# A transformer chain on one core: the rope opening gets own buffers and V in halves, the quantised FFN computes its scales earlier, and the GQA context outputs are split by bank

## The chip, the cores and the metric

The kernel runs on one core of a Trainium2 chip. The metric is the device time of one execution in microseconds (us); the lower the better. The engines are TensorE (PE in the profile; its weight loads are PEld), VectorE (DVE), ScalarE (ACT), GpSimd (POOL) and SyncE (SP), which issues the DMAs. Each engine runs its own list of instructions in the order written; semaphores tie the lists together.

## The reference, cut to what matters

Eight stages follow on one another over x of shape 8 x 128 x 256 (1024 tokens of 256 features), each with a layernorm and a residual:

```python
x = x + L0_xattn(layernorm(x), ctx, pos)   # rope attention, 32 heads of 8
x = x + L0_ffn(layernorm(x))               # routed experts and a shared one
x = x + L1_xattn(layernorm(x), ctx, mask)  # GQA, 16 heads of 128 on 8 key/value heads
x = x + L1_ffn(layernorm(x))               # quantised (block-wise fp8) gated FFN
x = x + L2_xattn(layernorm(x), ctx, pos)   # rope attention
x = x + L2_ffn(layernorm(x))               # gated FFN
x = x + L3_xattn(layernorm(x), ctx, pos)   # rope attention
x = x + L3_ffn(layernorm(x))               # routed experts in groups
```

In the rope attention, queries and keys are rotated by angles of their positions before the product, and softmax(q k / sqrt(8)) v is projected by Wout. In the quantised FFN, inputs, weights and the hidden `silu(gate) * up` are rounded in blocks of 32 to fp8 with a scale of max|block| / 448 each.

## The kernel before, in words

Activations stay in SBUF with features on partitions. Every fp32 product runs as three matmuls on split operands (`product`, L368 to L370: high x high, high x low, low x high); ACT makes the high part by a copy and DVE or POOL the low part by a subtraction. PSUM is eight banks of 512 floats (`PS`). The order of every engine's work is written out by hand, and the waits on semaphores (`wait_ge`) set what runs beside what.

**A rope stage** (functions `rope` in each engine's block, three times) has an opening and a loop. In the opening PE turns x (`ln_forward`), and the layernorm of each half u of the tokens goes through DVE (`stats`, `norm`: L1541 to L1547), ACT (`normed`: L698), PE (`ln_back`: L1034), ACT (`normed_hi`: L739) and DVE (`normed_lo`: L1554). Eight rotations t = 0 to 7 (`rotate`) make keys (t = 0, 1, 4, 5) and queries (2, 3, 6, 7): PE multiplies, DVE takes the products with cosine and sine (`rot_mul`: L1529, L1530), POOL adds them (`add`: L520), ACT copies the high part (`rot_hi`: L730), POOL or DVE subtracts the low part (`rest`: L525; `rot_rest`: L1535), and SP writes the two parts to DRAM and reads them back in the layout of the heads (`write`, `read`). PE also makes the values V (24 matmuls into banks 4 to 7) and ACT copies them out (L764). The products of rotations 0, 1, 4 and 5 lie in `rot_a` and `rot_b`, which for them are the same memory as the probabilities `pT`. Between the pieces PE runs eight filler matmuls (`busy`: L1073).

The loop then runs over 32 units of 8 heads: POOL masks the keys (`masked`: L535), PE makes the scores (`score`: L1109, two matmuls a unit), DVE takes the row maxima (L1591), PE turns them (L1117), ACT copies them into row 96 to 99 of the queries (`max_row`: L775), PE makes the transposed scores (`score_t`: L1126, eight matmuls), ACT the probabilities (`probs`: L783), and PE weighs the values (L1139) and turns the outputs (L1147). Rows 96 to 99 of the masked keys are constants (`own_heads`: L723). Rotations 6 and 7 use banks 5 and 6, which V also uses, and run inside the first units:

```python
if i in (0, 2):
    rotate(6 + i // 2)
```

Ahead of its loop ACT waits for all four low parts of the keys (`act.wait_ge(rp_klo, 4 * (a + 1))`), since `pT` is the memory of rotations 4 and 5.

**The GQA stage** (`gqa`) runs over eight key/value heads. For each: scores (L1391), mask and softmax on DVE and ACT, the output projection of the head before, q, k and v of the head after, turned probabilities (L1408), context outputs in banks 4 to 7 (L1414), their high part by ACT (L975) and low part by DVE (L1856), each for a half of two banks. DVE also quantises one chunk of the next stage's weights in each head, ahead of those low parts (`mx_front`: L347 to L356); POOL scales the probabilities (`norm`: L638), splits weights (L625) and rounds (`mx_round`: L360 to L363). The scores of the next head are written into the same banks 4 to 7.

**The quantised FFN** (`ffn` with `mx`) runs over eight chunks of 128 hidden features, each in two halves u. DVE's order for chunk c is

```python
gate_tok(c, 0); quant_tok(c, 0); gate_tok(c, 1)
if c: g_rest(c - 1, 0); g_rest(c - 1, 1)
quant_tok(c, 1)
```

where `gate_tok` (L1734) multiplies silu by the up part, `quant_tok` is six steps of `quant_blocks` (maximum L332, scale L334, reciprocal L335, division L337, exponent mask L338, rounding constant L339), and `g_rest` (L1748) is a low part. POOL adds and subtracts the constant and multiplies by the scale (`rounded`: L360 to L363) and splits weights (L571). PE's `g_turn(c, u)` (L1229) turns the rounded half into the bank that `gate_tok(c + 1, u)` has read, `down` multiplies, and `ab_tok(c + 1, u)` makes gate and up of the next chunk.

Of the kernel before, what the change touches and what calls it, by code (L numbers as in the profile page):

```python
# [32 lines left out]
T = B * S  # L33
# [16 lines left out]
UNITS = 4 * B  # L50
WARM = 8
# [17 lines left out]
def build(nc, x_t, ctx_t, pos_rows, mask_row, mask_col, rope_w, rope_b, router_w, ffn_w0, ffn_w1,  # L69
# [6 lines left out]
    with ExitStack() as ctx:  # L76
# [69 lines left out]
        f(FSZ - 8 * FW - 2048 - 12 * T - RW)  # L146
# [6 lines left out]
        rot_ab = [pT.rearrange("p v h t -> p (v h t)").rearrange("p (s a t) -> p s a t", s=2, a=2),  # L153
# [110 lines left out]

        def wait_x(eng, p, u):

            if p == 0:
                eng.wait_ge(s_x[u], 16)
            else:
                eng.wait_ge(x_out, 2 * (p - 1) + u + 1)  # L270
# [57 lines left out]
        def quant_blocks(dve, step, src, ta, tb, s):  # L328
# [6 lines left out]
            step(dve.reciprocal(rc, sc))  # L335
            blocks, over = scaled(ta, s[:, 2])
# [174 lines left out]
        def _(pool):  # L511
            def rope(a, p):
# [36 lines left out]
                add(4)  # L549
                rest(4)  # L550
                masked(UNITS * a + 2)
                add(5)
                rest(5)
                for i in range(3, UNITS):
                    masked(UNITS * a + i)
                    if i in (3, 5):
                        add(6 + i // 5)
# [64 lines left out]
            def gqa():  # L622
# [23 lines left out]
                def head(g, s, first=False, qkv=True, o=True):  # L646
                    if o and not first:
                        split_o(g + 1, 1 - s)
                    norm(g)
# [28 lines left out]
        def _(act):  # L678
# [42 lines left out]
            def rope(a, p):  # L721
# [20 lines left out]
                own_heads(0)  # L742
                own_heads(1)
# [10 lines left out]
                own_heads(2)  # L754
                own_heads(3)
                rot_hi(2)
                normed(p, 1)
                rot_hi(3)
                normed_hi(1)
                rot_hi(4)  # L760
                rot_hi(5)
                act.wait_ge(v_mm, a + 1)
                for n in range(4):
                    act.activation(v_heads[:, 2 * n:2 * n + 2, :, 0:8].rearrange("p b h d -> p (b h) d"),  # L764
# [31 lines left out]
                act.wait_ge(rp_klo, 4 * (a + 1))  # L796
                w0, n0 = UNITS * a, 16 * a
                for i in range(UNITS + 1):
# [10 lines left out]
                    if i in (3, 5):  # L809
                        rot_hi(6 + i // 5)  # L810
# [116 lines left out]
            def gqa(p):  # L927
# [26 lines left out]
                def head(g, s, i, first=False, qkv=True, o=True):  # L954
# [18 lines left out]
                    for u in range(2):  # L973
                        act.wait_ge(l_av, 2 * g + u + 1)
                        act.activation(  # L975
                            lo_hi_t[:, :, half(u)].rearrange("p h (b t) -> p b h t", b=4),
                            PS[:, 4 + 2 * u:6 + 2 * u, :].rearrange("p a (b h t) -> p (a b) h t", b=2, h=2),
# [32 lines left out]
        def _(pe):  # L1010
# [35 lines left out]
            def rope(a, p):  # L1046
# [3 lines left out]
                def rotate(t):  # L1050
# [3 lines left out]
                    if t == 6:  # L1054
                        pe.wait_ge(v_ev, 4 * (a + 1))
# [904 lines left out]
```

## Time and profile before

| what | us |
|---|---|
| median of three runs (1293.5 to 1293.9) | 1293.79 |
| profiled execution: its own time | 1294.52 |
| profiled execution: span from first to last instruction | 1292.7 |

The profile is of one execution. Each row has the engine's busy time or the start and length of an instruction, in microseconds from the span's start; "idle before <- releaser" is the time in which the engine waited and the instruction that ended it. The three rope stages begin at about 0, 711 and 925 us, GQA at 342, the quantised FFN at 570; their line numbers are those of the kernel before.

### The profile page before, as it was taken

To read this page: it belongs to the slowest core of one execution; us is meant where nothing else is said; L and a number is where in the kernel's file an instruction comes from. 1 tells how busy PE (TensorE), PEld (TensorE's weight loads), DVE (VectorE), ACT (ScalarE), POOL (GpSimd) and SP (SyncE) were. 2 spreads that over 40 slices of the span, in tenths; PEclk is the share of its full clock that TensorE was granted. 3 is DMA by queue.
4 is the path that set the end of the run, shared out by engine and by line. 5 is a ranking of instruction groups with operands and counts; after the bars stand their busy time and mean duration, and the time that the engine had idled before them with its cause. 6 is when DMAs were issued, how large, how long until landed. Compare 5 with 4: busy or idle time off the path is not lost.

```text
span 1292.7 us, 19493 instructions
## 1 busy us (share of the span) xinstructions
PE 1132.4 (88%) x7164; PEld 912.6 (71%) x7164; DVE 698.0 (54%) x1156; ACT 568.4 (44%) x1032; POOL 660.7 (51%) x453
## 2 busy tenths in 40 slices
PE   3799889999699999955786789989879988999997
PEld 3577668888577887845775667767657766888886
DVE  4565633323558878888775656554545664333223
ACT  4367543333443444322222457743336754333333
POOL 1577224666425354344776567414266722666664
PEclk8899989999889999977888899989989999999999
DMA  3740013343201011010000451021073002333332
GB/s 110 194 117 2 26 36 102 109 106 110 90 21 65 33 33 45 1 37 0 1 1 1 139 163 26 2 94 41 17 205 105 2 26 55 110 107 108 106 109 78
DMA packets 42025, 88.32 MB, mean 68 GB/s; under 512 B 6976, under 2 KB 14144, under 8 KB 41696
## 3 DMA queue, kind: packets, MB, share of 16 engines
q1 hardware_dynamic: 41952, 87.33, 23.4%
q8 instruction: 48, 0.79, 0.3%
q14 instruction: 25, 0.20, 0.1%
HBM read 73.55 MB, written 13.76 MB: 68 GB/s over the span
## 4 chain that ended last, share of the span: by engine, by line
PE 72%; DVE 15%; POOL 5%; ACT 4%; issue 3%; DMA 0%; POOLq 0%; SPq 0%; DVEq 0%; ACTq 0%
PE PS L368 17%; PE PS L370 16%; PE PS L369 16%; PE PS L1126 7%; PE PS L1139 4%; PE PS L1109 4%; PE PS L1391 2%; PE PS L1147 2%; PE PS L1117 2%; POOL AR L535 1%; POOL AF L520 1%; PE PS L1364 1%; DVE AF L337 1%; DVE AF L1734 1%; DVE st L1476 1%
## 5 line engine op out<-in xcount | busy, mean ns | idle before, releaser
L368 PE MATMUL PS<-h_hi_t,AR 128*128 128x512 f32 x560 | 225.0, 402 | 15.7 <-ACT AF L764 8.9
L369 PE MATMUL PS<-h_lo_t,AR 128*128 128x512 f32 x560 | 222.3, 397 | 0.0
L370 PE MATMUL PS<-h_hi_t,AR 128*128 128x512 f32 x560 | 222.1, 397 | 0.0
L571 POOL TENSOR_TENSOR AR<-AF,AR 128x256 fp32r<-128x256 f32 (+1 forms) x122 | 128.3, 1052 | 182.3 <-ACT AR L836 148.2
L1728 DVE TENSOR_TENSOR AF<-AF,PS 128x512 f32<-128x512 f32 x98 | 67.4, 688 | 269.3 <-ACT AF L851 269.1
L535 POOL TENSOR_TENSOR AR<-AF,col 96x1024 fp32r<-96x1024 f32 x96 | 184.4, 1922 | 54.3 <-PE PS L1126 54.2
L578 POOL TENSOR_TENSOR AF<-AF 128x512 f32<-128x512 f32 x78 | 129.8, 1665 | 133.1 <-DVE AF L1728 133.1
L851 ACT ACTIVATE AF<-PS 128x512 f32<-128x512 f32 x106 | 63.4, 598 | 255.1 <-PE PS L370 255.0
L1591 DVE TENSOR_REDUCE AF<-PS 128x8 f32<-128x1024 f32 x96 | 117.5, 1224 | 90.8 <-PE PS L1109 90.8
L368 PEld LDWEIGHTS PS<-h_hi_t,AR 128*128 128x128 f32 x560 | 107.6, 192 | 42.4 <-ACT AF L764 10.4
L368 PE MATMUL PS<-AR 128*128 128x512 f32 x308 | 128.4, 417 | 7.5 <-POOL AR L571 4.9
L783 ACT ACTIVATE AF<-PS 128x512 f32<-128x512 f32 x192 | 104.2, 594 | 55.5 <-PE PS L1126 55.5
L370 PEld LDWEIGHTS PS<-h_hi_t,AR 128*128 128x128 f32 x560 | 107.7, 192 | 23.5
L369 PEld LDWEIGHTS PS<-h_lo_t,AR 128*128 128x128 f32 x560 | 107.8, 192 | 22.2
L370 PE MATMUL PS<-AR 128*128 128x512 f32 x308 | 122.8, 399 | 0.0
L369 PE MATMUL PS<-AR 128*128 128x512 f32 x308 | 122.5, 398 | 0.0
L1126 PE MATMUL PS<-AR 100*128 100x128 f32 x768 | 105.6, 280 | 1.6 <-ACT AR L775 1.6
L1126 PEld LDWEIGHTS PS<-AR 100*128 100x128 f32 x768 | 93.1, 191 | 12.2 <-ACT AR L775 12.0
L368 PEld LDWEIGHTS PS<-AR 128*128 128x128 f32 x308 | 59.1, 192 | 30.0 <-issue 11.1
L1748 DVE TENSOR_TENSOR AR<-AF,AR 128x512 fp32r<-128x512 f32 x106 | 76.1, 718 | 4.9 <-ACT AR L863 4.9
L370 PEld LDWEIGHTS PS<-AR 128*128 128x128 f32 x308 | 59.2, 192 | 13.1
L1109 PE MATMUL PS<-AR 96*128 96x512 f32 x192 | 67.1, 431 | 1.2 <-DVE AF L1591 1.2
(214 smaller groups left out, 2076.5 us busy)
## 6 DMA issues: line engine op xcount, KB each, us to landing
AF<-in_ffn_w SPq DMA_DIRECT2D x53, 256.0 KB, 4.0
AF<-cw_tab SPq DMA_DIRECT2D x52, 256.0 KB, 4.0
turned<-AF SPq DMA_DIRECT2D x24, 512.0 KB, 4.8
AF<-turned SPq DMA_DIRECT2D x36, 256.0 KB, 4.4
AR<-turned SPq DMA_DIRECT2D x36, 256.0 KB, 4.5
AF<-in_ffn_w SPq DMA_DIRECT2D x53, 128.0 KB, 2.0
AF<-in_gqa_w SPq DMA_DIRECT2D x8, 640.0 KB, 4.9
AF<-in_ffn_w SPq DMA_DIRECT2D x8, 384.0 KB, 3.1
```

Source lines behind the costliest of these rows:

```text
L368: pe.matmul(dst, wh, mh, start=start and i == 0, stop=False)
L369: pe.matmul(dst, wh, ml, start=False, stop=False)
L370: last = pe.matmul(dst, wl, mh, start=False, stop=stop and i == len(sides) - 1)
L535: pool.tensor_tensor(k_msk[0:96, w % 4], K_all[0:96, GL * c + 2 * v:GL * c + 2 * v + 2, b * S:b * S + S] .unsqueeze(2).to_broadcast(shape) ...
L571: pool.tensor_tensor(w_lo_t[:, s, part], src, f32(w_hi_t[:, s, part]), ALU.subtract).then_inc(lo, 1)
L578: pool.tensor_tensor(g_t[:, u, :], g_t[:, u, :], cw_t[:, s, half(u)], ALU.mult).then_inc(g_cw, 1)
L783: act.activation(pT[:, w % 2, 4 * g:4 * g + 4].rearrange("p h t -> p (h t)"), PS[:, 2 + g, :], ACT.Exp, scale=HD ** -0.5).then_inc(at_exp, 1)
L1109: mm = pe.matmul(PS[:, g, :], q_aug[0:96, GL * c + 2 * v + g, b * S:b * S + S], k_msk[0:96, w_ % 4, g].rearrange("p j t -> p (j t)"), star ...
L1126: mm = pe.matmul(PS[:, 2 + g, j * P:j * P + P], k_msk[0:100, w_ % 4, g, j, :], q_aug[0:100, GL * c + 2 * v + g, b * S:b * S + S], start=Tr ...
L1591: dve.tensor_reduce(row_max[:, w % 2, :], PS[:, 0:2, :].rearrange("p a (h t) -> p (a h) t", t=S), AX_X, ALU.max).then_inc(at_mx, 1)
L1728: dve.tensor_tensor(dst[:, u, :], sil_t[:, u, :], PS[:, 5 + 2 * u, :], ALU.mult).then_inc(gm, 1)
L1748: dve.tensor_tensor(g_lo_t[:, u, :], PS[:, 4 + 2 * u, :] if mx else g_t[:, u, :], f32(g_hi_t[:, u, :]), ALU.subtract).then_inc(g_lo, 1)
```

## The change

It touches three places. In the rope openings, rotations 0, 1, 4 and 5 get a buffer of their own (`rot_first`) instead of `pT`; the second half's layernorm (`norm(1)`, `normed(p, 1)`, `ln_back(p, [1])`, `normed_hi(1)`) is ordered ahead of rotation 4 on every engine; V is made in two halves (`values(0)`, `values(1)`), the first ahead of rotation 5; rotation 6 comes ahead of the loop and waits for three of the four copies of V; rotation 7 comes in unit 1; the high parts of rotations 4 and 5 move into ACT's loop, and POOL's order follows them; `own_heads` fills the constant rows once and again only where GQA has overwritten one slot. In the quantised FFN the three steps of the scales become a function of their own, and DVE's order changes. In GQA the context outputs' high and low parts are taken bank by bank, with semaphores to match, and POOL scales the probabilities ahead of the weight split.

```diff
@@ line 48: top @@
+OWN_SLOTS = [range(4), [0], []]
+OWN_MADE = [4, 5, 5]
@@ line 143: buffers of build @@
-f(FSZ - 8 * FW - 2048 - 12 * T - RW)
+rot_first = f(2048)
+f(FSZ - 8 * FW - 4096 - 12 * T - RW)
...
-rot_ab = [pT.rearrange("p v h t -> p (v h t)").rearrange("p (s a t) -> p s a t", s=2, a=2),
+rot_ab = [rot_first.rearrange("p (s a t) -> p s a t", s=2, a=2),
@@ line 262: build @@
+def quarter(x):
+return slice(x * 2 * S, (x + 1) * 2 * S)
@@ line 325: build, beside quant_blocks @@
-def quant_blocks(dve, step, src, ta, tb, s):
+def block_scales(dve, step, src, s):
@@ line 333: build, quant_blocks @@
+def quant_blocks(dve, step, src, ta, tb, s):
@@ line 547: gpsimd, rope @@
     masked(UNITS * a)
     masked(UNITS * a + 1)
     add(4)
+    masked(UNITS * a + 2)
     rest(4)
-    masked(UNITS * a + 2)
     add(5)
+    masked(UNITS * a + 3)
     rest(5)
-    for i in range(3, UNITS):
+    for i in range(4, UNITS):
         masked(UNITS * a + i)
-        if i in (3, 5):
-            add(6 + i // 5)
+        if i in (4, 5):
+            add(2 + i)
 def ffn(fi, p):
     n, cb = FFN_CHUNKS[fi], CHUNK_BASE[fi]
@@ line 644: gpsimd, gqa @@
                     qw_s[:, s]).then_inc(qw_r, 1)
     def head(g, s, first=False, qkv=True, o=True):
+        norm(g)
         if o and not first:
             split_o(g + 1, 1 - s)
-        norm(g)
         if qkv:
             split_qk(g + 2, s)
         mx_round(g, s)
@@ line 739: scalar, rope @@
         act.activation(h_hi_t[:, :, half(u)], PS[:, 4 + 2 * u:6 + 2 * u, :], ACT.Copy).then_inc(h_hi, 1)
     root(0)
-    own_heads(0)
-    own_heads(1)
+    for n in OWN_SLOTS[a]:
+        own_heads(n)
     if p == 0:
         act.wait_ge(rw_in, 32)
         act.activation(rw_hi_t[:, 0:4 * D], rw_raw[:, 0:4 * D], ACT.Copy)
@@ line 751: scalar, rope @@
     rot_hi(1)
     root(1)
     act.activation(exp_seed[:], col[:, 6:7], ACT.Exp)
-    own_heads(2)
-    own_heads(3)
+    normed(p, 1)
     rot_hi(2)
-    normed(p, 1)
+    normed_hi(1)
     rot_hi(3)
-    normed_hi(1)
-    rot_hi(4)
-    rot_hi(5)
-    act.wait_ge(v_mm, a + 1)
     for n in range(4):
+        act.wait_ge(v_mm, 2 * a + 1 + n // 2)
         act.activation(v_heads[:, 2 * n:2 * n + 2, :, 0:8].rearrange("p b h d -> p (b h) d"),
                        PS[:, 4 + n, :].rearrange("p (h d) -> p h d", d=HD),
                        ACT.Copy).then_inc(v_ev, 1)
@@ line 793: scalar, rope @@
-    act.wait_ge(rp_klo, 4 * (a + 1))
@@ line 806: scalar, rope @@
-        if i in (3, 5):
-            rot_hi(6 + i // 5)
+        if i in (1, 2, 4, 6):
+            rot_hi(4 + (1, 2, 4, 6).index(i))
@@ line 970: scalar, gqa, head @@
-        for u in range(2):
-            act.wait_ge(l_av, 2 * g + u + 1)
+        for x in range(4):
+            act.wait_ge(l_av, 4 * g + x + 1)
...
-                lo_hi_t[:, :, half(u)].rearrange("p h (b t) -> p b h t", b=4),
-                PS[:, 4 + 2 * u:6 + 2 * u, :].rearrange("p a (b h t) -> p (a b) h t", b=2, h=2),
+                lo_hi_t[:, :, quarter(x)].rearrange("p h (b t) -> p b h t", b=2),
+                PS[:, 4 + x, :].rearrange("p (b h t) -> p b h t", b=2, h=2),
@@ line 1052: tensor, rope, rotate @@
-            pe.wait_ge(v_ev, 4 * (a + 1))
+            pe.wait_ge(v_ev, 4 * a + 3)
@@ line 1090: tensor, rope @@
     busy(WARM, 0)
     rotate(2)
     rotate(3)
+    ln_back(p, [1])
     rotate(4)
+    def values(u):
+        wv = w(1536, D)
+        for b in range(4 * u, 4 * u + 4):
+            c = slice(b * S, b * S + S)
+            mm = product(pe, PS[:, 4 + b // 2, (b % 2) * D:(b % 2) * D + D],
+                         [(ctx_hi[:, c], ctx_lo[:, c], *wv)])
+        mm.then_inc(v_mm, 1)
+    values(0)
     rotate(5)
-    ln_back(p, [1])
     pe.wait_ge(h_lo, 2 * p + 2)
-    wv = w(1536, D)
-    for b in range(B):
-        c = slice(b * S, b * S + S)
-        mm = product(pe, PS[:, 4 + b // 2, (b % 2) * D:(b % 2) * D + D],
-                     [(ctx_hi[:, c], ctx_lo[:, c], *wv)])
-    mm.then_inc(v_mm, 1)
+    values(1)
+    rotate(6)
     def score(w_):
         b, c, v = unit(w_)
@@ line 1161: tensor, rope, loop over units @@
-            pe.wait_ge(k_one, 4 * (a + 1))
+            pe.wait_ge(k_one, OWN_MADE[a])
@@ line 1179: tensor, rope, loop over units @@
-        if i in (0, 2):
-            rotate(6 + i // 2)
+        if i == 1:
+            rotate(7)
@@ line 1369: tensor, gqa, out @@
-            pe.wait_ge(l_olo, 2 * g + u + 1)
+            pe.wait_ge(l_olo, 4 * g + 2 * u + 2)
@@ line 1382: tensor, gqa, head: scores @@
-            if not first:
-                pe.wait_ge(l_olo, 2 * g - 1 + u)
...
+                if b % 2 == 0 and not first:
+                    pe.wait_ge(l_olo, 4 * g - 3 + 2 * u + b // 2)
@@ line 1413: tensor, gqa, head: outputs @@
-            mm.then_inc(l_av, 1)
+                if b % 2 == 1:
+                    mm.then_inc(l_av, 1)
@@ line 1506: vector, layernorm @@
-            quant_blocks(dve, link, h_tok[:, NT * u:NT * u + NT, :].rearrange("p t d -> p (t d)"),
-                         *hq_tmp[u], qs[:, u]).then_inc(h_fr, 1)
+            src = h_tok[:, NT * u:NT * u + NT, :].rearrange("p t d -> p (t d)")
+            block_scales(dve, link, src, qs[:, u])
+            quant_blocks(dve, link, src, *hq_tmp[u], qs[:, u]).then_inc(h_fr, 1)
@@ line 1572: vector, rope @@
     normed_lo(0)
     stats(p, 1)
     rot_mul(2)
+    norm(1)
     rot_rest(2)
     rot_mul(3)
-    norm(1)
+    normed_lo(1)
     rot_rest(3)
     rot_mul(4)
-    normed_lo(1)
     rot_mul(5)
     if p == 0:
         dve.wait_ge(s_act0, 2)
@@ line 1624: vector, rope, loop over units @@
-        if i in (4, 6):
-            rot_rest(4 + i // 2)
+        if i in (5, 7):
+            rot_rest(6 + i // 7)
@@ line 1735: vector, ffn @@
+    def scales_tok(c, u):
+        dve.wait_ge(gm, 2 * (cb + c) + u + 1)
+        block_scales(dve, link, q_sets[c % 2][1][:, u, :], qs_by[:, 2 * (c % 2) + u])
...
-        dve.wait_ge(gm, 2 * (cb + c) + u + 1)
@@ line 1752: vector, ffn, mx @@
     if mx:
         for c in range(n):
             gate_tok(c, 0)
-            quant_tok(c, 0)
+            scales_tok(c, 0)
             gate_tok(c, 1)
             if c:
                 g_rest(c - 1, 0)
+            quant_tok(c, 0)
+            if c:
                 g_rest(c - 1, 1)
+            scales_tok(c, 1)
             quant_tok(c, 1)
         g_rest(n - 1, 0)
         g_rest(n - 1, 1)
@@ line 1851: vector, gqa, head @@
-        for u in range(2):
-            dve.wait_ge(l_ohi, 2 * g + u + 1)
+        for x in range(4):
+            dve.wait_ge(l_ohi, 4 * g + x + 1)
...
-                lo_lo_t[:, :, half(u)].rearrange("p h (b t) -> p b h t", b=4),
-                PS[:, 4 + 2 * u:6 + 2 * u, :].rearrange("p a (b h t) -> p (a b) h t", b=2, h=2),
-                f32(lo_hi_t[:, :, half(u)]).rearrange("p h (b t) -> p b h t", b=4),
+                lo_lo_t[:, :, quarter(x)].rearrange("p h (b t) -> p b h t", b=2),
+                PS[:, 4 + x, :].rearrange("p (b h t) -> p b h t", b=2, h=2),
+                f32(lo_hi_t[:, :, quarter(x)]).rearrange("p h (b t) -> p b h t", b=2),
```

## Rows read from the trace of the kernel before

**Rows 1.** The page, part 4: the chain that ended last, by engine.
```profile
PE 72%; DVE 15%; POOL 5%; ACT 4%; issue 3%; DMA 0%; POOLq 0%; SPq 0%; DVEq 0%; ACTq 0%
```

**Rows 2.** Timeline of PE, second rope opening: start, length, line, tiles [idle before].
```profile
723.49 0.39 PE L368 MATMUL PS<-h_hi_t,AR 128*128 128x512 f32 x1
...
734.28 1.07 PE L1034 MATMUL PS<-ident,h_tok 128*128 128x128 f32 x8 [0.88 <-ACT h_tok L698]
...
737.85 0.58 PE L368 MATMUL PS<-AR,ctx_hi 128*128 128x256 f32 x1 [2.50 <-DVE h_lo_t L1554]
...
743.14 0.91 PE L1109 MATMUL PS<-AR 96*128 96x512 f32 x2
...
746.23 0.50 PE L368 MATMUL PS<-h_hi_t,AR 128*128 128x512 f32 x1 [2.18 <-ACT AF L764]
...
766.56 0.71 PE L1109 MATMUL PS<-AR 96*128 96x512 f32 x2
```

**Rows 3.** Stretches: PE, PEld, DVE, ACT, POOL busy, granted clock, DMA share, GB/s.
```profile
723.00:737.00 14.00, 10.21 (x47) 7.71 (x45) 9.24 (x21) 6.98 (x10) 7.69 (x5) 0.99 0.69 201
737.80:743.10 5.30, 5.25 (x24) 5.25 (x25) 1.20 (x2) 0.63 (x1) 4.56 (x4) 0.50 0.69 184
```

**Rows 4.** Timeline of DVE in the first and second rope opening.
```profile
26.74 0.16 DVE L1543 SCALAR_TENSOR_TENSOR shift<-mv,rstd 128x2 f32<-128x2 f32 x1
...
726.44 0.69 DVE L1529 TENSOR_TENSOR AF<-PS,cos_t 128x512 f32<-128x512 f32 x1 [1.92 <-PE PS L370]
...
731.80 1.27 DVE L1543 SCALAR_TENSOR_TENSOR shift<-mv,rstd 128x2 f32<-128x2 f32 x1
```

**Rows 5.** Instructions by line and shape, 712 to 830 us: count, busy, mean ns.
```profile
L535 POOL TENSOR_TENSOR AR<-AF,col 96x1024 fp32r<-96x1024 f32 x32 | 61.5, 1922 | 18.1 <-PE PS L1126 18.1
L1591 DVE TENSOR_REDUCE AF<-PS 128x8 f32<-128x1024 f32 x31 | 38.0, 1224 | 31.6 <-PE PS L1109 31.6
...
L1126 PE MATMUL PS<-AR 100*128 100x128 f32 x232 | 31.9, 280 | 0.5 <-ACT AR L775 0.5
...
L520 POOL TENSOR_TENSOR AF<-AF 128x512 f32<-128x512 f32 x8 | 10.2, 1278 | 16.6 <-DVE AF L1530 16.6
...
L730 ACT ACTIVATE AF<-AF 128x512 fp32r<-128x512 f32 x8 | 5.0, 630 | 8.0 <-POOL AF L520 8.0
```

**Rows 6.** Timeline of PE in the first and third rope opening.
```profile
33.25 0.63 PE L368 MATMUL PS<-h_hi_t,AR 128*128 128x512 f32 x1
...
76.29 0.71 PE L1109 MATMUL PS<-AR 96*128 96x512 f32 x2
...
936.62 0.47 PE L368 MATMUL PS<-h_hi_t,AR 128*128 128x512 f32 x1 [0.62 <-DVE h_lo_t L1554]
...
980.69 0.71 PE L1109 MATMUL PS<-AR 96*128 96x512 f32 x2
```

**Rows 7.** Timeline of ACT, first rope opening.
```profile
21.17 1.99 ACT L723 ACTIVATE AR<-col 4x1024 fp32r<-4x1024 f32 x2
```

**Rows 8.** Timelines of PE and DVE around a GQA head's end.
```profile
465.43 3.84 PE L1391 MATMUL PS<-AF 128*128 128x128 f32 x32 [1.13 <-DVE AR L1856]
...
464.16 2.46 DVE L1856 TENSOR_TENSOR AR<-PS,AR 128x1024 fp32r<-128x1024 f32 x2
```

**Rows 9.** Timeline of DVE in the quantised FFN.
```profile
608.89 0.69 DVE L1734 TENSOR_TENSOR AF<-AF,PS 128x512 f32<-128x512 f32 x1 [0.96 <-ACT AF L848]
...
647.35 0.69 DVE L337 TENSOR_TENSOR AF<-AF 128x512 f32<-128x512 f32 x1
...
650.81 1.44 DVE L337 TENSOR_TENSOR AF<-AF 128x512 f32<-128x512 f32 x1
652.29 1.15 DVE L338 TENSOR_SCALAR AF<-AF 128x512 int32<-128x512 int32 x1
...
658.69 0.69 DVE L1748 TENSOR_TENSOR AR<-PS,AR 128x512 fp32r<-128x512 f32 x1 [3.59 <-ACT AR L863]
...
687.99 0.69 DVE L1734 TENSOR_TENSOR AF<-AF,PS 128x512 f32<-128x512 f32 x1
```

## The prediction

> **What bounds the kernel now.** I read the chain that ended last first: PE holds 72% of it and DVE 15% [rows 1], so the three edits can only pay where PE stands still or where PE's clock falls because it stood still. Then I read the timeline of PE in the second rope opening [rows 2]. Rotation 2 starts at 723.49; PE idles 0.88 us ahead of the second half's transposes, 2.50 us ahead of V, then waits 2.18 us for the copies of V before rotation 6; the sixth unit past the start (score 6) begins only at 766.56, and from there the loop runs with PE never idle. So the time at which score 6 starts is what the opening hands to the loop, and I measure the opening by it. The stretches show the second cost [rows 3]: up to 737 us the granted clock is 0.99, while V runs it is 0.50, the lower of the two levels (1.2 GHz against 2.4), right after those idle times; 24 V matmuls take 5.25 us there.
>
> In GQA the reader is to see that PE waits 1.13 us ahead of each head's scores, that the wait ends with the first low part, and that DVE enters that low part at 464.16 with no idle time shown: it comes from `mx_front`, so DVE and not ACT's copy is late [rows 8]. In the quantised FFN DVE's first gate of chunk 1 starts at 608.89 and that of chunk 7 at 687.99, 13.18 us a chunk; in each, DVE idles 3.59 us until ACT has split the second half [rows 9].
>
> **Rope opening, step by step (second stage).** Rotations 2 and 3 follow on each other: 12 matmuls to 726.44, where DVE starts on them [rows 4], 2.8 us each back to back, to 729.2. DVE is done with `rot_mul(2)` at 727.7 and now does `norm(1)` at once instead of behind `rot_rest(2)` and `rot_mul(3)`. The small `shift` step in it takes 1.27 us where an add on POOL runs beside it and 0.16 us where none does [rows 4]; here add 2 runs beside it, so the shift is there at 729.1. ACT normalises two tiles (1.0) and PE turns them at 730.2 to 731.3 instead of 734.28 to 735.35 (1.07, [rows 2]). PE idles 1.0 us for it, the only idle time above 0.8 until score 0. Then rotation 4 (6 matmuls, 1.4), half of V, rotation 5 (1.4), half of V. V is priced between 5.25 us (clock as before) and half of that; I take half, 2.6, since the long idle ahead of it is gone, and keep the other for the range. The high and low part of the second half (1.0 and 1.2) are there at 733.9, before the second half of V asks for them at 735.4. V ends at 737.0. Rotation 6 waits for the third copy: two copies of 128x512 at about 0.6, one started after V's end and one behind it, so 737.8 to 740.6. Score 0 starts at 740.6 instead of 743.14, but with rotation 6 behind it.
>
> From there the low parts set the pace. Row maxima (1.22), the turn and copy, `score_t` (1.1 for its eight matmuls) and two probabilities lead to `rot_hi(4)` at 746.0 (0.63) [rows 5]. Behind it in POOL's order stand rest 4 (1.28), add 5 (1.28), masked 3 (1.92): 750.4. Rest 5 waits for `rot_hi(5)`, which is behind the probabilities of unit 1: 751.05. Then rest 5, masked 4, add 6, masked 5, add 7, masked 6: three times 1.28 and three times 1.92, 9.6 us, to 760.6 [rows 5]. Each score waits for its mask, so score 6 starts at 760.6 instead of 766.56: 6.0 us. PE alone would be there at 757.5; POOL's new queue gives back 3.1 us, and behind the waiting rests stand the masks, for which PE waits. SP's queue keeps its order: the write and read of rotation 2 move 0.9 us later, their landing stays just ahead of score 0, and the parts of the second half are wanted only in unit 16, 25 us later.
>
> From rotation 2 to score 6 that is 37.1 us. In the third stage rotation 2 starts at 936.62, so score 6 comes at 973.8 instead of 980.69: 6.9. In the first stage `own_heads` runs four times instead of twice at 21.17, with ACT not idle before or after it and the split of the rope weights behind it [rows 7]: two more cost 1.99 us, and the two taken out later were in nobody's way. Rotation 2 starts at 35.25 instead of 33.25, score 6 at 72.3 instead of 76.29 [rows 6]: 4.0. Sum of the three: 16.9 us. With V and rotation 6 at the low clock each opening loses about 2.3 us again.
>
> **GQA.** DVE's first piece is now one bank, 128x512 at 0.69 as in [rows 4], instead of 1.23 (half of 2.46, [rows 8]); the scores of that bank start some 0.5 us earlier, and the second piece is done before the second bank is asked for (0.9 us of scores each). Seven heads follow a head: 3.5 us. Bounds: nothing, if ACT's four copies instead of two make the later banks late, and 7 x 1.13 = 7.9 if the whole wait went; DVE's arrival excludes more than 0.5 a head. The probabilities scaled ahead of the weight split change nothing: PE is still at its matmuls when they are wanted.
>
> **Quantised FFN.** The second gate no longer stands behind three steps of the first half, and the DVE wait of 3.59 us gets those steps to fill it. Without that wait DVE needs 13.18 - 3.59 = 9.6 us a chunk. But the three steps of the second half now run while POOL rounds the first half. The division takes 0.69 us with POOL idle and 1.44 beside it, the mask 1.15 beside it [rows 9]; a POOL step takes 1.28 [rows 5]. I add 0.75 for each of three steps, 2.2 us, and 0.6 for a shorter wait that stays until the first half is split: 12.4 a chunk, 0.8 less than now. Six chunks give 4.7. In chunk 0 the steps had run under a wait for silu; now they come after it, some 2.8 us beside the weight split on POOL, less the 0.96 us that DVE idled ahead of chunk 1 [rows 9]: 1.8 lost. Together 2.9, say 3. Bounds: 10.5 a chunk if the second half's steps meet no POOL step (6 x 2.7 - 1.8 = 14 gained), and 13.5 if a scale step is blocked as well (3.7 lost).
>
> The Trainium skill, page "SBUF — State Buffer", section "Who interferes with whom", says that a VectorE instruction with two SBUF inputs and a GpSimd instruction that reads SBUF shut each other out for a whole instruction. The trace agrees with 0.16 against 1.27 us for the shift and 0.69 against 1.44 for the division. By that rule taken to its end, each of the eight exposed steps of a chunk would wait for a whole POOL step, which is rival (e).
>
> **The sum.** 16.9 + 3.5 + 3 = 23.4. The profiled execution took 1294.52, so 1271.1; the median of the runs shown is 0.7 lower, which gives 1270.4 us.
>
> **Rivals.** (a) The clock stays low in V and rotation 6. For it: PE still idles 1.0 us and then 0.8 us ahead, and it was low after such gaps before. Against it: before, 0.88 and 2.50 us came within 4 us. Price 3 x 2.3 = 6.9: 1277. (b) The FFN gains nothing or loses up to 3.7, because POOL is nearly always busy there and DVE's steps meet it: price 3 to 6.7, about 1275 to 1277. Against it: the 3.59 us are real idle time. (c) The FFN's steps fall into POOL's gaps and its chunk reaches 10.5 us: 11 more, 1259. (d) (a) and (b) together: 1283. (e) Slower than before: in the FFN, DVE's eight exposed steps and POOL's run strictly in turn. A chunk has eight POOL steps of 1.28 or less, near 9.6 us, and DVE's 9.6; one after the other that is 19 us, 6 more a chunk, 36 lost: 1310. It decides from a chunk of 17 us on (21 us lost over six chunks and 1.8 in the first). Against it: the maxima, gates and low parts take the same 0.69 us with POOL busy, so most of the work overlaps. (f) The openings gain nothing because score 6 is set by a transfer: reads landing 2 us later than I put them cost 2 us per opening, not all: 1276; nothing in [rows 2] waits for a DMA.
>
> **Chances.** Forecast (1266 to 1273) 0.45; (a) or (f) 0.2; (b) 0.15; (d) 0.05; (c) 0.1; (e) 0.03; no change that can be told 0.02. About 0.2%, 2.6 us, is what a measurement of this kernel can tell from no change. Faster 0.95, same 0.02, slower 0.03. The range reaches to (c) and (d): 1260 to 1283 leaves out (e), no change and the outer half of (c) and (d).
>
> **What would show it.** In the changed trace: score 6 about 37 us behind rotation 2 in each opening; the first rotation 2 some 2 us later than now; a granted clock above 0.9 while V runs; POOL without idle time from rest 5 to masked 6, and PE idle ahead of scores 3 to 6 only; in GQA a wait of about 0.6 instead of 1.13 us ahead of the scores; in the FFN a chunk of 12.4 us, with DVE's idle time gone and its second division near 1.4 us instead of 0.69. Wrong would make it: V at 0.50 again, masks that come later than I put them, or FFN chunks of 13 us and more.

## The result, and the profile after

The changed kernel takes 1290.15 us, the median of 20 runs (1284.85 to 1294.07), against 1293.59 us of the kernel before in the same sessions (20 runs): a ratio of 0.9973, 95% interval 0.9962 to 0.9983. It is faster by 3.5 us, where 23 were forecast. The profiled execution took 1289.83 us, its span is 1288.0.

To see where the time went I cut both traces at PE's first layer-norm transposes of each stage. Differences are after minus before, in us:

| stretch | before | after | difference | forecast |
|---|---|---|---|---|
| start to first transposes | 17.57 | 19.76 | +2.2 | – |
| first rope stage | 134.08 | 136.63 | +2.6 | -4.0 |
| first FFN | 190.44 | 191.17 | +0.7 | 0 |
| GQA | 226.70 | 223.07 | -3.6 | -3.5 |
| quantised FFN | 142.60 | 137.41 | -5.2 | -3 |
| second rope stage | 130.53 | 131.07 | +0.5 | -6.0 |
| FFN behind it | 83.25 | 82.46 | -0.8 | 0 |
| third rope stage | 130.87 | 129.77 | -1.1 | -6.9 |
| last FFN | 236.69 | 236.69 | 0.0 | 0 |

GQA and the quantised FFN gave what was forecast or more. The three openings, which were to give 16.9 us, together cost 2.0.

The 2.2 us at the start are no part of the change. The first rotations run in the same order in both kernels, but at different granted clocks. PE in the profiled execution of after, then in that of a kernel whose start is as in after (the rope part alone, below); columns are start, length, line, tiles:

```profile
15.67 0.63 PE L378 MATMUL PS<-ctx_lo,AR 128*128 128x512 f32 x1
```
```profile
14.98 0.39 PE L372 MATMUL PS<-ctx_lo,AR 128*128 128x512 f32 x1
```

The same matmul takes 0.63 us at the lower level and 0.39 at the upper; the twelve of the first rotations make 1.8 of the 2.2 us. Over the profiles of all the kernels below this part takes 17.3 to 20.1 us, with the old rope opening (17.3 and 19.7) as with the new. GQA has such a part too: unchanged, it took 226.7 us in the profile of before and 223.9 in that of the rope part alone; changed, 222.9 to 223.1 in some profiles and 220.1 to 220.6 in others. At like clock the change gives 3.3 to 3.8 either way.

The second opening of after on PE, which answers to [rows 2]:

```profile
719.48 0.47 PE L377 MATMUL PS<-h_hi_t,AR 128*128 128x512 f32 x1 [0.62 <-DVE h_lo_t L1567]
...
726.37 1.06 PE L1039 MATMUL PS<-ident,h_tok 128*128 128x128 f32 x8 [1.20 <-ACT h_tok L708]
...
733.77 0.50 PE L377 MATMUL PS<-h_hi_t,AR 128*128 128x512 f32 x1 [0.69 <-ACT AF L770]
...
738.10 0.70 PE L1120 MATMUL PS<-AR 96*128 96x512 f32 x2 [1.32 <-issue]
740.21 1.19 PE L1120 MATMUL PS<-AR 96*128 96x512 f32 x2 [1.41 <-DVE AF L1604]
...
742.29 1.97 PE L1137 MATMUL PS<-AR 100*128 100x128 f32 x8 [0.46 <-ACT AR L781]
744.06 0.73 PE L377 MATMUL PS<-h_hi_t,AR 128*128 128x512 f32 x1
...
749.29 0.71 PE L1120 MATMUL PS<-AR 96*128 96x512 f32 x2
...
756.34 1.19 PE L1120 MATMUL PS<-AR 96*128 96x512 f32 x2 [1.75 <-issue]
...
763.42 0.71 PE L1120 MATMUL PS<-AR 96*128 96x512 f32 x2
```

These are rotation 2, the transposes of the second half, rotation 6, score 0, score 1, `score_t` 0, rotation 7, score 2, score 4 and score 6. Up to rotation 6 it runs as the prediction has it: the idle time ahead of V is gone. From score 0 on there are four waits of 0.4 us and more, and behind the first two everything is slow: score 1 already takes 1.19 us for score 0's 0.70, `score_t` takes 1.97 us for its eight matmuls, where eight in a row at the upper clock take 1.11 (280 ns each, overlapped, [rows 5]), and rotation 7 lasts from 744.06 to 749.29, 5.2 us for a rotation of 2.8. The granted clock (the last but two of the columns), which answers to [rows 3]:

```profile
720.50:737.00 16.50, 14.39 (x77) 11.74 (x75) 11.23 (x20) 7.06 (x12) 10.01 (x7) 1.00 0.79 210
...
741.00:750.00 9.00, 8.54 (x27) 6.41 (x25) 1.49 (x2) 2.09 (x4) 4.36 (x3) 0.53 0.45 129
...
756.00:760.00 4.00, 3.66 (x27) 2.45 (x28) 1.25 (x2) 0.37 (x1) 4.00 (x4) 0.57 0.50 152
```

V now runs at the full clock, 24 matmuls at 0.12 us apart; the stretch at 1.2 GHz has moved from V to rotation 7 and comes again after the wait for score 4. That wait is POOL's. Timeline of POOL, then of ACT, in the same stretch:

```profile
745.50 1.27 POOL L534 TENSOR_TENSOR AF<-AF 128x512 fp32r<-128x512 f32 x1 [8.15 <-ACT AF L740]
...
747.96 1.90 POOL L544 TENSOR_TENSOR AR<-AF,col 96x1024 fp32r<-96x1024 f32 x1
753.11 1.27 POOL L534 TENSOR_TENSOR AF<-AF 128x512 fp32r<-128x512 f32 x1 [3.25 <-ACT AF L740]
754.34 1.90 POOL L544 TENSOR_TENSOR AR<-AF,col 96x1024 fp32r<-96x1024 f32 x1
```
```profile
744.30 0.60 ACT L789 ACTIVATE AF<-PS 128x512 f32<-128x512 f32 x1 [0.26 <-PE PS L1137]
744.79 0.63 ACT L740 ACTIVATE AF<-AF 128x512 fp32r<-128x512 f32 x1
...
752.40 0.63 ACT L740 ACTIVATE AF<-AF 128x512 fp32r<-128x512 f32 x1
```

POOL stands still for 8.15 us ahead of rest 4 and for 3.25 ahead of rest 5, each time until ACT's `rot_hi` (L740), which stands behind the probabilities (L789) in ACT's loop. Mask 4 stands behind rest 5 and ends at 756.24; score 4 starts at 756.34.

GQA's low part on DVE and the scores behind it on PE, for [rows 8]; and DVE in the quantised FFN, for [rows 9]:

```profile
468.15 2.48 DVE L1875 TENSOR_TENSOR AR<-PS,AR 128x512 fp32r<-128x512 f32 x4
...
468.88 3.84 PE L1402 MATMUL PS<-AF 128*128 128x128 f32 x32 [0.59 <-DVE AR L1875]
```
```profile
637.40 0.68 DVE L1747 TENSOR_TENSOR AF<-AF,PS 128x512 f32<-128x512 f32 x1
...
640.95 0.69 DVE L1764 TENSOR_TENSOR AR<-PS,AR 128x512 fp32r<-128x512 f32 x1 [0.94 <-ACT AR L868]
...
646.00 1.56 DVE L346 TENSOR_TENSOR AF<-AF 128x512 f32<-128x512 f32 x1
...
649.55 0.67 DVE L1747 TENSOR_TENSOR AF<-AF,PS 128x512 f32<-128x512 f32 x1
```

GQA's wait fell from 1.13 to 0.59 us (over the seven heads from 1.12 to 1.22 before to 0.59 to 0.68). The FFN chunk shown takes 649.55 - 637.40 = 12.15 us; over the six chunks from the first gate of chunk 1 (612.30) to that of chunk 7 (686.06) the mean is 12.29, for 13.18 before. DVE's wait is 0.94 for 3.59, and the division beside POOL takes 1.56.

Ratios leave out runs more than 1.5% above the fastest of their kernel; below these are three of the twelve with idle matmuls, and the profile of that kernel is of one of them (1299.59 us).

### The profile page after: what moved, and what is told of

The parts are those of the page before. It is cut to its first block, busy times and chain, and to the rows that moved or that the text cites. A ratio compares the mean times of both kernels' runs of the same rounds, so it can differ in the third digit from the quotient of the medians.

```text
span 1288.0 us, 19541 instructions
## 1 busy us (share of the span) xinstructions
PE 1135.0 (88%) x7164; PEld 911.8 (71%) x7164; DVE 719.3 (56%) x1172; ACT 564.5 (44%) x1041; POOL 663.7 (52%) x453
## 4 chain that ended last, share of the span: by engine, by line
PE 74%; DVE 14%; ACT 5%; POOL 3%; issue 3%; DMA 0%; POOLq 0%; DVEq 0%; SPq 0%; ACTq 0%
PE PS L377 17%; PE PS L379 16%; PE PS L378 16%; PE PS L1137 7%; PE PS L1150 4%; PE PS L1120 4%; PE PS L1402 2%; PE PS L1158 2%; PE PS L1128 2%; DVE AF L346 1%; PE PS L1375 1%; ACT h_tok L708 1%; DVE AR L1764 1%; DVE AF L347 1%; DVE st L1488 1%
## 5 line engine op out<-in xcount | busy, mean ns | idle before, releaser
L588 POOL TENSOR_TENSOR AF<-AF 128x512 f32<-128x512 f32 x78 | 129.7, 1663 | 133.4 <-DVE AF L1741 133.4
L1604 DVE TENSOR_REDUCE AF<-PS 128x8 f32<-128x1024 f32 x96 | 117.5, 1224 | 115.9 <-PE PS L1120 115.9
L789 ACT ACTIVATE AF<-PS 128x512 f32<-128x512 f32 x192 | 104.7, 596 | 61.6 <-PE PS L1137 60.5
L379 PE MATMUL PS<-AR 128*128 128x512 f32 x308 | 122.0, 396 | 0.0
L378 PE MATMUL PS<-AR 128*128 128x512 f32 x308 | 121.9, 396 | 0.0
L1137 PE MATMUL PS<-AR 100*128 100x128 f32 x768 | 108.3, 285 | 4.1 <-ACT AR L781 4.1
L1137 PEld LDWEIGHTS PS<-AR 100*128 100x128 f32 x768 | 95.7, 196 | 15.7 <-ACT AR L781 15.7
```

Source lines behind the costliest of these rows:

```text
L378: pe.matmul(dst, wh, ml, start=False, stop=False)
L379: last = pe.matmul(dst, wl, mh, start=False, stop=stop and i == len(sides) - 1)
L588: pool.tensor_tensor(g_t[:, u, :], g_t[:, u, :], cw_t[:, s, half(u)], ALU.mult).then_inc(g_cw, 1)
L789: act.activation(pT[:, w % 2, 4 * g:4 * g + 4].rearrange("p h t -> p (h t)"), PS[:, 2 + g, :], ACT.Exp, scale=HD ** -0.5).then_inc(at_exp, 1)
L1137: mm = pe.matmul(PS[:, 2 + g, j * P:j * P + P], k_msk[0:100, w_ % 4, g, j, :], q_aug[0:100, GL * c + 2 * v + g, b * S:b * S + S], start=Tr ...
L1604: dve.tensor_reduce(row_max[:, w % 2, :], PS[:, 0:2, :].rearrange("p a (h t) -> p (a h) t", t=S), AX_X, ALU.max).then_inc(at_mx, 1)
```

## The experiments

Two theories. **Clock**: with rotation 6 ahead of the loop, PE has nothing to do beside the first row maximum, falls to 1.2 GHz, and runs two score steps and rotation 7 at half pace. **Queue**: `rot_hi(4)` and `rot_hi(5)`, put behind the probabilities, hold POOL's rests and with them masks 3 and 4. Lengths "score 0 to 6" are of the second opening: before 23.4, forecast 20.0, after 25.3. They hang on where the clock happens to fall: with the same rope opening it is 23.4, 23.5 and 25.5 us in three profiles of the old one, and 25.3 and 23.1 in two of the new. Differences of 2 us in that column show nothing. Ratios are to the kernel before, timed beside each, with the 95% interval.

| kernel | median us | ratio | score 0 to 6 | rope stages in the profile |
|---|---|---|---|---|
| rope part alone | 1303.65 | 1.0082 (1.0058 to 1.0106) | 23.1 | 136.5, 129.1, 132.1 |
| GQA and FFN alone | 1283.16 | 0.9923 (0.9902 to 0.9944) | 23.5 | 133.0, 130.0, 129.2 |
| FFN alone | 1286.35 | 0.9944 (0.9924 to 0.9964) | 25.5 | 134.1, 129.9, 129.1 |
| after, idle matmuls | 1289.33 | 0.9942 (0.9917 to 0.9966) | 22.9 | 139.6, 133.6, 135.6 |
| after, `rot_hi` early | 1279.13 | 0.9882 (0.9859 to 0.9906) | 21.4 | 133.4, 127.2, 127.1 |
| after, rotation 7 early | 1296.68 | 1.0013 (0.9992 to 1.0034) | 25.2 | 137.9, 137.0, 129.3 |
| both | 1263.51 | 0.9761 (0.9743 to 0.9779) | 15.8 | 131.9, 121.5, 122.0 |
| `rot_hi` early, rotations 6, 7 back | 1278.19 | 0.9870 (0.9856 to 0.9885) | 21.7 | 133.0, 127.3, 128.4 |
| both, late constants | 1260.75 | 0.9754 (0.9734 to 0.9774) | 15.8 | 127.3, 121.2, 122.6 |
| that, `own_heads` two and two | 1260.27 | 0.9735 (0.9718 to 0.9752) | 15.8 | 128.4, 121.5, 121.7 |
| that, read 2 first | 1262.49 | 0.9752 (0.9735 to 0.9768) | 16.9 | 126.8, 121.2, 121.9 |
| that, norm and V as before | 1285.46 | 0.9934 (0.9919 to 0.9950) | 16.9 | 133.8, 130.7, 129.1 |

The three lines that begin with "that" change the kernel with late constants.

**The rope part alone** (the diff without its hunks in `quant_blocks`, `gate_tok`, `head` and the GQA loops):

> The kernel before with the change's part in the rope stages alone. The prediction's sum gives -16.9 us for it (a ratio of 0.987). The clock theory (TensorE runs short of work after rotation 6, falls to its lower granted clock, and rotation 7 and two score steps run at half pace) and the queue theory (GpSimd waits for rot_hi(4), which stands behind probs in ScalarE's loop, with the masks behind it) both expect +2 to +5 us: the first opening +4 to +5, the other two -1 to +1 each; a ratio of 1.001 to 1.004.

It is slower by 0.8%, some 10 us, more than either theory said; its runs go from 1294 to 1307 us, and the longer they are the lower their granted clock (0.944 down to 0.934). The profiled one is the shortest of them; its three rope stages differ from before by +2.4, -1.4 and +1.2 us, and the first by less than the 4 to 5 us that were expected. So the rope part loses, by an amount that hangs on the clock.

**GQA and FFN alone** (the other hunks), and **the FFN alone**:

> The kernel before with the change's parts in the GQA stage and the quantised FFN, the rope stages as before. If the stages add up as the two profiles have them: -8.5 to -9.5 us (a ratio of 0.993), more than the whole change gave. If the rope part had carried any of the gain, less than the whole change: a ratio of 0.997 or more.

> The kernel before with the quantised FFN's part of the change alone. By the two profiles the quantised FFN stage took 5.0 us less and GQA 3.8: here -5 us, a ratio of 0.996, and the difference to the run with both parts is GQA's. The prediction had -3 (0.998). If the FFN's gain is not its own but hangs on GQA's or rope's changes, 0.999 to 1.000.

As expected: 10 us for both, 7 for the FFN alone (interval 5 to 10). In the profile its stage takes 137.09 us against 142.60. The intervals of the two overlap, so GQA's share rests on its stage, 226.68 us without its part and 220.17 with it (2.8 of that is the clock, see above).

**Idle matmuls** (`busy(n, 2)` five times ahead of score 0, six times behind it, twice behind the first turn):

```diff
 if i < UNITS:
     score(w0 + i)
+if i == 0:
+    busy(6, 2)
```

> The changed kernel with 13 idle matmuls in each rope opening (5 ahead of score 0, 6 behind it, 2 behind the first turn of the row maxima) whose product nobody reads. Clock theory: the granted clock stays near 1.0 from rotation 6 to score 3, rotation 7 takes about 2.8 us for 5.1, score 3 starts 2 to 4 us sooner after ln_back, and the kernel gains 6 to 12 us over the three openings (a ratio to before of 0.989 to 0.993), less where the fillers delay the next step. Queue theory alone: the wait ahead of score 4 grows by what the earlier steps gain, and the time stays within 2 us of the changed kernel's.

PE in the second opening, scores 3 and 4, and two stretches:

```profile
748.67 0.72 PE L1120 MATMUL PS<-AR 96*128 96x512 f32 x2 [0.62 <-POOL AR L544]
...
752.54 0.70 PE L1120 MATMUL PS<-AR 96*128 96x512 f32 x2 [1.32 <-issue]
```
```profile
737.00:753.40 16.40, 14.43 (x103) 10.41 (x102) 7.32 (x9) 5.97 (x12) 9.46 (x7) 1.00 0.64 184
753.40:773.80 20.40, 20.40 (x141) 15.02 (x141) 9.81 (x13) 9.21 (x19) 12.79 (x8) 0.50 0.50 144
```

In this execution the first half of the clock theory holds: the clock stays up, and score 3 comes 40.0 us behind the first layer-norm transposes for 43.6. Then PE waits for POOL's masks at scores 3 and 4, and runs 20.4 us at 1.2 GHz inside the loop: here the fall was moved, not cured. The runs go from 1276 us (mean granted clock 0.959) to 1303 (0.936); no trace of a short one is kept, so that these lack the second stretch is not shown. The interval of the ratio touches that of the changed kernel, so a gain is not shown either.

**`rot_hi` early**:

```diff
-if i in (1, 2, 4, 6):
-    rot_hi(4 + (1, 2, 4, 6).index(i))
+if i in (4, 6):
+    rot_hi(4 + i // 2)
 # and ahead of the loop:
+rot_hi(4)
+rot_hi(5)
```

> The changed kernel with rot_hi(4) and rot_hi(5) put back ahead of ScalarE's loop over the units. Queue theory: GpSimd's idle time ahead of rest(4) (8.15 us in the second opening) falls under 2 us, the wait of 1.75 us ahead of score 4 goes, and each opening gains 2 to 3 us (a ratio to before of 0.990 to 0.993). Clock theory alone: rotation 7 stays at half clock at about 5 us, score 3 starts where it did, and the kernel gains under 3 us in all.

PE (score 0, rotation 7, scores 2, 4, 6), then POOL (rests 4 and 5, mask 4):

```profile
734.94 0.70 PE L1122 MATMUL PS<-AR 96*128 96x512 f32 x2 [1.35 <-issue]
...
740.90 0.73 PE L377 MATMUL PS<-h_hi_t,AR 128*128 128x512 f32 x1
...
746.12 0.67 PE L1122 MATMUL PS<-AR 96*128 96x512 f32 x2
...
750.83 0.67 PE L1122 MATMUL PS<-AR 96*128 96x512 f32 x2
...
756.36 0.71 PE L1122 MATMUL PS<-AR 96*128 96x512 f32 x2
```
```profile
734.07 1.27 POOL L534 TENSOR_TENSOR AF<-AF 128x512 fp32r<-128x512 f32 x1
...
738.37 1.27 POOL L534 TENSOR_TENSOR AF<-AF 128x512 fp32r<-128x512 f32 x1
741.18 1.90 POOL L544 TENSOR_TENSOR AR<-AF,col 96x1024 fp32r<-96x1024 f32 x1 [1.54 <-PE PS L1139]
```

The queue theory's numbers came out, somewhat larger: POOL no longer waits for ACT, score 4 has no wait, the rope stages take 3.2, 3.8 and 2.7 us less than after. Rotation 7 still takes 5.2 us, so this is the queue alone, with what hung on it: the second fall of the clock, which came behind the wait for score 4, is gone too (granted clock 1.00 from 750 to 757 us).

**Rotation 7 early**, alone and together with `rot_hi` early:

```diff
 if i < UNITS:
     score(w0 + i)
+if i == 0:
+    rotate(7)
...
-if i == 1:
-    rotate(7)
 # DVE: rot_mul(6) ahead of its loop, and in it
-if i in (0, 2):
-    rot_mul(6 + i // 2)
+if i == 1:
+    rot_mul(7)
```

> The changed kernel with rotation 7 moved up between score 0 and score 1, where TensorE waits 1.41 us for VectorE's first row maximum, with rot_mul(6) ahead of that maximum; ScalarE's order stays. Clock theory: TensorE has work of its own there, the stretch at 1.2 GHz between score 0 and score 3 goes or shrinks, score 3 comes 3 to 5 us sooner after the first layer-norm transposes than the 43.6 us of the changed kernel, and 6 to 10 us of the three openings are gained (a ratio to before of 0.990 to 0.993), with the wait ahead of score 4 still there. Queue theory: score 3 comes sooner, but score 4 waits by so much longer for its mask, and the kernel gains under 3 us (a ratio of 0.995 to 0.997).

> Both at once: rotation 7 between score 0 and score 1, and rot_hi(4) and rot_hi(5) ahead of ScalarE's loop. If clock and queue are two causes, their gains add up: 11 us of the queue and 6 us or more of the clock, a ratio to before of 0.980 to 0.984. If the queue alone counts, it is the 0.988 of the run with rot_hi early. If the stretch at 1.2 GHz only moves into the loop, as it did with idle matmuls, between 0.988 and 1.000 with a wide scatter.

Alone it is 0.4% slower than the changed kernel, where the clock theory expected a gain and the queue theory a smaller one: both missed. PE's score 3, and the stretch that begins there:

```profile
747.49 1.22 PE L1120 MATMUL PS<-AR 96*128 96x512 f32 x2 [2.92 <-POOL AR L544]
```
```profile
747.00:774.30 27.30, 26.81 (x175) 19.32 (x176) 10.03 (x14) 11.36 (x23) 17.30 (x11) 0.50 0.58 157
```

PE reaches score 3 sooner, waits 2.92 us for the mask that stands behind rest 4, and the clock is at 1.2 GHz for the next 27.3 us: the fall now follows the queue's wait. Together the two gain far more than their sum, and more than the 0.980 to 0.984 that was expected of two separate causes. Over the changed kernel's 0.9973, early `rot_hi` gave -0.009 and early rotation 7 +0.004; both give -0.021, about 27 us. The second opening on PE, of the kernel that has both and the late constants (score 0, rotation 7, scores 1, 3, 6):

```profile
725.30 0.71 PE L1122 MATMUL PS<-AR 96*128 96x512 f32 x2 [0.94 <-issue]
725.85 0.40 PE L377 MATMUL PS<-h_hi_t,AR 128*128 128x512 f32 x1
...
728.59 0.63 PE L1122 MATMUL PS<-AR 96*128 96x512 f32 x2
...
733.20 0.68 PE L1122 MATMUL PS<-AR 96*128 96x512 f32 x2
...
741.09 0.71 PE L1122 MATMUL PS<-AR 96*128 96x512 f32 x2
```
```profile
725.00:742.00 17.00, 15.90 (x151) 11.85 (x154) 11.22 (x14) 9.72 (x20) 16.04 (x11) 1.00 0.65 177
```

Rotation 7 takes 2.7 us in the gap, the clock is 1.00 throughout, and score 6 comes 15.8 us behind score 0.

**Rotations 6 and 7 back** behind scores 0 and 2, with `rot_hi` early:

> rot_hi(4) and rot_hi(5) ahead of ScalarE's loop, and rotations 6 and 7 back in TensorE's loop behind score 0 and score 2, where the kernel before has them; V by halves and the new norm order stay. Clock theory: rotation 6 covers the wait for the first row maximum again, rotation 7 runs at 2.4 GHz, but TensorE stands idle 2.8 us longer ahead of score 0, which waits for the read of rotation 2: about the time of the run with rot_hi early, 0.986 to 0.990. If moving rotation 6 out of the loop was worth its 2.8 us, three times 2 to 3 us slower than that run: 0.993 to 0.995.

The same time as `rot_hi` early within the intervals. Score 0 now waits 4.91 us:

```profile
731.75 1.19 PE L1121 MATMUL PS<-AR 96*128 96x512 f32 x2 [4.91 <-issue]
```

So rotation 6 ahead of score 0 by itself gained nothing: it fills a wait there and opens one behind score 0. The comparison is not clean, since behind the 4.91 us rotation 6 begins at the lower clock and takes 4.4 us (732.74 to 737.16) for 2.8.

**Late constants.** With both, the first opening still took 20.5 us from score 0 to 6. `rot_mul(6)` stood behind the cast of `mcol`.

```diff
-if p == 0:              # ahead of the loop
-    ... wr_lo, mcol
+                        # the same five lines behind the loop, ahead of residual(0)
```

> Rotation 7 and rot_hi early together, and in the first opening VectorE's two small steps for the routing (wr_lo, and the cast of mcol, which took 4.33 us beside GpSimd) put behind its loop, since rot_mul(6) stands behind them there. If that order alone keeps the first opening from the gain of the other two: score 0 to score 6 falls from 20.4 to about 16 us in the first stage, 3 to 5 us gained, a ratio to before near 0.972. If own_heads or the transfers set it: no change, 0.976.

The cast on DVE where it stood, in the kernel with both, then behind the loop (in the changed kernel it took 1.88 us):

```profile
52.62 4.33 DVE L1601 CAST mcol<-mcol 128x8 f32<-128x8 uint8 x1
```
```profile
139.45 0.17 DVE L1644 CAST mcol<-mcol 128x8 f32<-128x8 uint8 x1
```

Score 0 to 6 falls to 15.8 us there as well, and the first rope stage from 131.9 to 127.3 us. The ratios of the two kernels, each with its interval, are not told apart.

**`own_heads` two and two**, **read 2 first**, on top of that:

```diff
-read(1)
 read(2)
+read(1)
```

> The kernel with late constants, with own_heads in the first stage twice at the start and twice behind the second root, as the kernel before has them. The prediction put 2.0 us on the two extra ones, which would come back here (0.0015 of the ratio); if ScalarE's time there is hidden behind the split of the rope weights on VectorE or the transfer of them, no change within 0.5 us of the stage's own time.

> The kernel with late constants, with the read of rotation 2 issued ahead of the read of rotation 1. TensorE waits 1.2 to 1.5 us ahead of score 0 with no releaser shown. If that is the landing of the read of rotation 2: the wait goes, 1.2 us an opening, 3.6 us in all (0.003 of the ratio). If it is GpSimd's first mask or another wait: no change.

With `own_heads` two and two the second half's statistics in the first opening begin 13.3 us behind the first half's, for 15.2, so the 2 us are real; but score 6 comes 52.7 us behind the first transposes for 51.6, and the stage takes 1.1 us more: the 2 us do not reach it. With read 2 first, score 0 of the second opening comes 28.6 us behind the transposes for 29.8 and shows no wait, so there it was the read of rotation 2 that held it; in the first and third 0.41 and 0.80 us are left. PE, score 0, rotation 7, score 1:

```profile
726.54 0.67 PE L1122 MATMUL PS<-AR 96*128 96x512 f32 x2
728.09 0.50 PE L377 MATMUL PS<-h_hi_t,AR 128*128 128x512 f32 x1 [0.87 <-DVE AF L1545]
...
730.95 0.63 PE L1122 MATMUL PS<-AR 96*128 96x512 f32 x2
```

Rotation 7 now waits 0.87 us for `rot_mul(6)`, and score 6 stands where it stood (45.50 for 45.57 us): a new wait took the gain.

**Norm and V as before** (the orders of `norm(1)`, `normed(p, 1)`, `ln_back(p, [1])` and V of the kernel before, rotations 6 and 7 and the rest as with late constants):

> The kernel with late constants, with the front of the opening as before the change: the second normalisation behind rot_rest(2) and rot_mul(3), its transposes behind rotation 5, V in one piece behind them. If the changed front is worth what the prediction gave it (score 0 some 2.5 us sooner, V at full clock another 2.6): 3 to 6 us an opening slower, a ratio 0.007 to 0.014 above that of late constants. If the read of rotation 2 holds score 0 anyway: within 2 us an opening, under 0.005.

```profile
729.98 0.39 PE L377 MATMUL PS<-AR,ctx_hi 128*128 128x256 f32 x1 [2.51 <-DVE h_lo_t L1569]
...
737.09 0.80 PE L377 MATMUL PS<-h_hi_t,AR 128*128 128x512 f32 x1 [3.98 <-ACT AF L772]
...
742.21 0.64 PE L1122 MATMUL PS<-AR 96*128 96x512 f32 x2
```
```profile
735.20:742.00 6.80, 4.91 (x12) 3.90 (x13) 0.00 (x0) 2.32 (x5) 2.80 (x2) 0.50 0.68 193
```

These rows are V, rotation 6 and score 0. The rope stages take 6.5, 9.5 and 6.5 us longer, more than the 3 to 6 expected. Some 2.4 us of that in each opening is the lower clock: it falls on rotation 6 in the second (5.1 us for 2.7) and on V in the other two (5.5 for 3.1). The prediction had score 0 sooner by 2.5 with rotation 6 (2.8) already done, 5.3 in all. The front of the opening was the good part of the change.

## Why the prediction was wrong

**The step that failed** is the one that begins "From there the low parts set the pace" and puts score 6 20.0 us behind score 0 (760.6 - 740.6). It took 25.3 us in the second opening, 25.5 in the first, 23.1 in the third. It named the right queue: masks 3 and 4 behind rests that wait for `rot_hi` behind the probabilities. But it priced every step ahead of that queue at the upper clock, and the probabilities of unit 1, which release rest 5, come only behind `score_t` 0 and rotation 7. Rest 5 was put 27.6 us behind rotation 2 (751.05 - 723.49); it started at 33.6 (753.11 - 719.48). From there to score 6 it took 10.3 us for 9.6, with POOL never idle, as forecast; so nearly all of the miss lies ahead of rest 5. From rotation 2 to score 6 the openings took 43.9, 43.9 and 41.8 us where 37.1 were forecast and 43.0, 43.1 and 44.1 were measured before. Without the queue the step measured 21.4, with rotation 7 early alone 25.2, with both 15.8. The forecast's 3.1 us for "POOL's new queue" is the term that was mis-sized: queue and clock feed each other, and removing both brought 9.5 us.

**Score 0** was put 17.1 us behind rotation 2 and came at 18.6 in the second opening, 18.5 and 18.7 in the others: the landing that was to "stay just ahead of score 0" was behind it. That is rival (f) with 1.3 us for 2; its cure alone did not pay, since the next wait took it.

**The first opening**: rotation 2 came 1.4 us later (36.79 for 33.25, less the 2.2 of the start), forecast 2.0 for the two extra `own_heads`.

**V and the second normalisation**: right. The long idle went (1.20 us was left, forecast 1.0), V ran at full clock, and rival (a), the low clock in V and rotation 6, fell. What (a) named did come, but one step later, where no rival had it.

**GQA**: right, 3.6 us for 3.5, the wait 0.59 for 0.6. **Quantised FFN**: mechanism right, 5.2 us for 3, and a mean chunk of 12.29 us for 12.4 in part by luck. The wait of 3.59 us was read as that of each chunk; it goes from 1.3 to 3.8 in the kernel before. Over the six chunks DVE's idle time fell from 3.35 to 1.23 us a chunk, not to 0.6, and its busy time rose from 9.83 to 11.07, by 1.2 and not by 2.2: the errors nearly cancel. Chunk 0 lost 1.4 us for 1.8, and 1.4 us came from the end of the stage, behind the first gate of chunk 7 (21.98 us for 23.40), which the forecast does not name. Rivals (b), (c) and (e) fell. (Price 3 of rival (b) leads to 1273.4, not 1275; nothing hangs on it.)

**What stays open**: what decides how long a fall of the clock lasts. After waits of 1.3 and 1.4 us it was about 10 us in one kernel, after 0.6 and 1.3 us 20.4 in another, after 2.92 us 27.3, with PE busy nearly all of that time. What decides whether it falls at all is open too: in the kernel with norm and V as before, PE waits the same 1.26, 0.88 and 2.51 us ahead of V in all three openings, and V runs at a granted clock of 1.00 in the second and of 0.52 and 0.50 in the others. In the kernel with the FFN alone, whose rope code is that of before, V runs at 1.00 behind the same waits in the second opening, where it ran at 0.50 in the kernel before.

The change forecast at 1270.4 us became a kernel of about 1260 (1258 to 1265 over the runs with late constants and with `own_heads` two and two), 2.5% under the kernel before, with two orders repaired and one moved.

## What to carry to other kernels

When work is moved forward out of a loop's start, look at what it covered there: the wait it leaves open can cost the clock of everything behind it, so fill it with other real work. Idle matmuls were run only with the queue in place, and there gained no more than can be told; whether they would do with the queue repaired was not run. Where two engines' queues meet, repair them together, since curing one lets the bound engine run sooner into the other. An experiment on one cause alone can show no gain, or a loss, for a cause that is worth half of the gain and more: rotation 7 early lost 0.4% alone and gave 1.2% with the queue repaired.

## What the runs showed of the hardware

- Waits of 1.32 and 1.41 us, close together, stood ahead of a stretch at 1.2 GHz (granted clock 0.53 from 741 to 750 us; it fell during the second, 0.62 from 739 to 740 us and 0.50 from 740 to 741). The Trainium skill, "TensorE: Matmul & The Clock Gate", section "A second HAM failure mode: psum-queue depth-cycling", describes a kernel in which short idle spells between groups of matmuls, if they are frequent, make the clock swing between its two levels; the row agrees.
- The clock did not come back at once when PE had work again: 20.40 us of 20.40 busy at a granted clock of 0.50 with idle matmuls, 26.81 of 27.30 with rotation 7 early.
- A cast of 128x8 elements on DVE took 4.33 us beside POOL's tensor steps and 0.17 with POOL idle. It outlasted a whole POOL step: it ended at 56.95, with the third of three steps of 1.90, 1.26 and 1.26 us that followed on each other from 52.57 to 56.91. The Trainium skill, "SBUF — State Buffer", section "Who interferes with whom", lists casts among the VectorE steps that can take the ports shared with GpSimd, and says that the one that comes second is blocked; the two rows agree in that the cast waited. The row maxima (L1604), which the same section has as never in conflict, took 1.21 to 1.23 us in the rows read.
- The same code differed by 2.2 us at the start and 2.8 in GQA between executions, with a lower granted clock where it was longer (GQA: 0.95 in the 223.07 us of after, 0.96 in the 220.17 of GQA and FFN alone).
